# Four-layer cross attention: second scores for the last layer's rows too, and two of their four exponentials placed in layer 0's step

## The chip, the cores and the metric

The kernel runs on one core of a Trainium2 chip. The metric is the time of one execution in microseconds (us), as the device measures it. PE is the matmul engine (PEld its weight loads), DVE the vector engine, ACT the scalar engine, POOL the GpSimd engine, SP the engine that issues most DMAs. Each runs its own instruction list in order; they meet at semaphores.

## The reference

x has 64 batches of 128 queries and 160 channels; the context of a batch has 77 tokens of 256 channels. Four cross attention layers with 20 heads of 8 channels follow each other; each ends in an output projection and a residual. Here all layers attend over all 77 tokens as the context's text, and the second and fourth add a branch for the last four "image" tokens. Only the last layer is touched by the change:

```
# layer 3; NUM_TOKENS = 4, so 73 text tokens and 4 image tokens
text_ehs = encoder_hidden_states[:, :-NUM_TOKENS]
ip_ehs = encoder_hidden_states[:, -NUM_TOKENS:]
scores_t = jnp.einsum('bhsd,bhtd->bhst', q, k_t) * attn_scale
probs_t = jax.nn.softmax(scores_t, axis=-1)
text_out = jnp.einsum('bhst,bhtd->bhsd', probs_t, v_t)
qsem = jnp.einsum('bhst,bte->bhse', probs_t, text_ehs)   # _l2norm of it, then
sem = jnp.einsum('bhse,bne->bhsn', qsem, ip_n)           # products with the image tokens
probs_ip = jax.nn.softmax(attn_scores + SEM_SCALE * sem, axis=-1)
out = (text_out + IP_SCALE * ip_out) @ W_out + b_out + residual
```

So the last layer needs its text probabilities twice: transposed (tokens on partitions) as a matmul operand, and as they are (queries on partitions) for the norm of `qsem` and its products, which the kernel gets from a Gram matrix of the context.

## The kernel before, in words

A **cell** is one layer of one batch. Cells are numbered c; layer(c) = c mod 4 and batch(c) = c // 4 - c mod 4, so neighbouring cells belong to different batches and do not depend on each other. Time is cut into **steps** t: each engine has a function `step(k, t)` (PE L925, ACT L1095, DVE L1334, POOL L1442, SP L598), and the order of the calls in it is the order of its instruction list. The steps repeat with period 4 (one batch) but for extra work every second or 24th step. I call them step 0 to step 3 by t mod 4; in step 3 the first scores of a layer 3 cell are made.

A cell c passes through these stages:

- Step c, PE `scores` (L770): first scores with queries on partitions, in the four PSUM banks of `ps_s`. A head group has 32 rows of the array (24 channels and up to 6 rows for the maxima), so four of these matmuls work in four row groups of the array.
- Step c, DVE `top_of` (L1177): the maximum of each head, into `top`.
- Layers 0 to 2: PE `turn_top` (L834) transposes `top`. For cells 16 to 247 ACT copies it to `top_t` (L1050) and SP issues four DMAs (`move_top`, L594) that put it into spare rows of `q_sb`; for the others DVE adds it (`add_top`, L1168). In step c + 1 PE makes the **second scores** (`exponents`, L804), transposed and with the maximum taken off, and ACT takes their exponential (`exps`, L1065) into `p_t`.
- Layer 3: DVE takes the maxima off (`less_top`, L1192) into `probs`, ACT exponentiates in place in four parts (`text_exps`, L1073), and in step c + 1 PE transposes the 14 pieces of `probs` (`turn`, L820), which ACT copies to `p_t` (L1063). POOL sets the image columns of `probs` to 0 before (`clear`, L1390) and to 1 after (`mark`, L1396).
- Step c + 2: PE `product` (L848) and `turn_back` (L881), DVE `results` (L1230, L1238), which the next step's `turn_out` (L904) waits for. Then in step c + 3 (layer 3: c + 7) the output projection: `project_out` (L915) with the first 128 channels, `project_rest` (L920) with the other 32. DVE `new_x` (L1328, L1330) adds bias and residual when `project_rest` is done.
- Layer 3 alone: Gram products on PE (`gram_wave`, L868, L873) in steps 1 and 2, `weigh` on DVE (L1217), and some twenty small DVE operations (`image_step`), most of them in step 0 and at its end.

Three details of order matter below.

In PE's step 1 to 3 `project_rest` sits inside `exponents`, in the two places where the fourth row group has nothing to do. In step 0 (cell t - 1 is of layer 3) it stands alone, before `turn_top`:

```
if out(t):
    project_out(k, t)
    if not topped(t - 1):
        project_rest(k, t, 0)
        project_rest(k, t, 1)
```

DVE's step 0 is: `top_of` x4, small operations 3 to 7, `new_x` (waits for `project_rest`), small operations 8 to 11, `results`, small operations 12 to 18. Then come the four `top_of` of step 1, and PE's `turn_top` of step 1 waits for these.

POOL builds `k_blocks` (L1408) of a cell once the second scores of the cell three before it are done. SP issues in order: `place_values` (L577, waits for ACT's copy of the values), `move_top`, `next_x` (L531), `store` (L537).

Before the loop the weights are loaded (`KEYS_IN`, `QUERIES_IN` on ACT's queue, then 16 small mask DMAs; contexts, x, `VALUES_IN`, the rest on SP's), and PE starts on the first values only when the query weights are in order.

## Time and profile before

| | |
|---|---|
| runs (us) | 2092.51, 2096.82, 2095.51; median 2095.51 |
| profiled execution (us) | 2092.44; its span from first to last instruction 2090.6 |
| granted PE clock, mean | 0.983 |
| PE busy | 2017.5 us, 97% |
| DVE busy | 1482.3 us, 71% |
| ACT busy | 1109.5 us, 53% |
| POOL busy | 460.5 us, 22% |

The profile is that of one execution, 1.8 us more than its span long. Times in the timelines count from the first instruction. The busy shares are means over the whole span; what an engine waits for in one step is only seen in the timeline of that step. Note that an f32 matmul leaves two records and a transpose one, so a count of 28 stands for 14 matmuls of second scores.

### The profile page before, as it was taken

How to read it: one execution, taken by the hardware profiler on the slowest of the kernel's cores; microseconds unless marked ns; L12 is line 12 of the kernel's file. 1: busy time of each engine (PE TensorE's matmuls, PEld its weight loads, DVE VectorE, ACT ScalarE, POOL GpSimd, SP SyncE). 2: the span in 40 equal slices, each digit the busy share in tenths (PEclk: the TensorE clock that was granted, in tenths of full speed). 3: DMA queues.
4: the chain of work that ended last, by engine and by line, in shares of the span. 5: the costliest groups of instructions: out<-in, count | busy, mean ns of one | idle time of the engine just before them, and what ended most of it. 6: DMA issues, size and time to landing. Idle time of an engine off the chain costs nothing.

```text
span 2090.6 us, 69512 instructions
## 1 busy us (share of the span) xinstructions
PE 2017.5 (97%) x26906; PEld 1725.8 (83%) x26906; DVE 1482.3 (71%) x4466; ACT 1109.5 (53%) x2907; POOL 460.5 (22%) x872
## 2 busy tenths in 40 slices
PE   5899999999999999999999999999999999999975
PEld 3688888888888888888888888888888888888764
DVE  3367777777777777777777777777777777777754
ACT  1355555555555555555555555555555555555431
POOL 1121222222122122222212222222221222222110
PEclk9999999999999999999999999999999999999986
DMA  4112111211211211111111111211112111121000
GB/s 113 55 41 56 47 49 50 54 47 44 55 48 42 56 47 53 47 51 51 43 56 48 48 51 46 54 46 53 49 43 56 47 49 50 47 54 29 24 9 5
DMA packets 107429, 100.28 MB, mean 48 GB/s; under 512 B 41880, under 2 KB 83872, under 8 KB 107104
## 3 DMA queue, kind: packets, MB, share of 16 engines
q1 hardware_dynamic: 105888, 94.37, 16.7%
q8 instruction: 217, 3.56, 0.7%
q10 hardware_dynamic: 1216, 1.47, 0.2%
q14 instruction: 108, 0.88, 0.1%
HBM read 34.13 MB, written 5.41 MB: 19 GB/s over the span
## 4 chain that ended last, share of the span: by engine, by line
PE 94%; DVE 2%; issue 2%; DMA 1%; ACT 0%; ACTq 0%; SPq 0%; POOLq 0%; DVEq 0%; POOL 0%
PE ps_s L770 12%; PE ps_c L848 12%; PE ps_s L804 9%; PE ps_c L915 8%; PE ps_k L672 6%; PE ps_k L868 6%; PE ps_q L749 5%; PE ps_c L904 5%; PE ps_s L820 5%; PE ps_k L697 5%; PE ps_k L873 4%; PE ps_c L881 4%; PE ps_c L920 3%; PE ps_k L700 2%; PE ps_q L834 2%
## 5 line engine op out<-in xcount | busy, mean ns | idle before, releaser
L1177 DVE TENSOR_REDUCE top<-ps_s 128x6 f32<-128x462 f32 (+3 forms) x1024 | 510.8, 543 | 36.5 <-PE ps_s L770 35.4
L1065 ACT ACTIVATE p_t<-ps_s 116x512 f32<-116x512 f32 (+1 forms) x768 | 376.0, 544 | 83.7 <-PE ps_s L804 76.7
L770 PE MATMUL ps_s<-k_blocks,q_sb 32*128 32x231 f32 (+1 forms) x3584 | 318.1, 375 | 1.9 <-ACT p_t L1065 1.9
L848 PE MATMUL ps_c<-p_t,v_rows 116*27 116x128 f32 (+1 forms) x7168 | 279.6, 278 | 6.0 <-ACT p_t L1065 3.5
L1408 POOL TENSOR_TENSOR k_blocks<-k_sb,mask_k 128x231 f32<-128x231 f32 x384 | 211.8, 573 | 265.7 <-PE ps_s L804 243.3
L1217 DVE TENSOR_TENSOR weighted<-ps_k,probs 128x462 f32<-128x462 f32 (+1 forms) x256 | 142.1, 555 | 172.3 <-PE ps_k L873 170.3
L770 PEld LDWEIGHTS ps_s<-k_blocks,q_sb 32*128 32x128 f32 x3584 | 214.1, 184 | 45.1 <-issue 7.9
L848 PEld LDWEIGHTS ps_c<-p_t,v_rows 116*27 116x27 f32 (+1 forms) x7168 | 208.8, 106 | 40.8 <-issue 16.3
L804 PE MATMUL ps_s<-q_sb,k_blocks 32*116 32x128 f32 (+1 forms) x5376 | 221.7, 284 | 8.7 <-DVE probs L1192 8.2
L1093 ACT ACTIVATE o_t<-ps_c 128x256 f32<-128x256 f32 x256 | 98.1, 383 | 238.4 <-PE ps_c L904 173.3
L1417 POOL TENSOR_TENSOR weighted<-weighted 128x720 f32<-128x720 f32 x64 | 92.7, 1449 | 595.3 <-DVE weighted L1217 595.3
L804 PEld LDWEIGHTS ps_s<-q_sb,k_blocks 32*116 32x116 f32 (+1 forms) x5376 | 183.0, 176 | 35.7 <-issue 18.9
L868 PE MATMUL ps_k<-gram,p_t 116*128 116x154 f32 x896 | 197.7, 302 | 4.8 <-DVE weighted L1217 4.6
L915 PE MATMUL ps_c<-o_t,wo_lead 128*128 128x128 f32 x1024 | 183.6, 302 | 2.4 <-ACT o_t L1093 2.4
L915 PEld LDWEIGHTS ps_c<-o_t,wo_lead 128*128 128x128 f32 x1024 | 134.7, 191 | 54.4 <-issue 50.4
L672 PE MATMUL ps_k<-context,wk 128*128 128x154 f32 (+1 forms) x1024 | 156.8, 296 | 9.2 <-POOL wk L516 8.7
L873 PE MATMUL ps_k<-gram,p_t 115*128 115x115 f32 (+1 forms) x896 | 165.3, 265 | 0.0
L920 PE MATMUL ps_c<-o_t,wo_tail 32*128 32x128 f32 x1024 | 163.8, 279 | 0.0
L1078 ACT ACTIVATE u_sb<-ps_c 128x256 f32<-128x256 f32 x256 | 98.1, 383 | 120.7 <-PE ps_c L848 120.7
L1230 DVE RECIPROCAL recip<-ps_c 128x21 f32<-128x21 f32 x256 | 75.6, 295 | 119.1 <-PE ps_c L881 115.0
L672 PEld LDWEIGHTS ps_k<-context,wk 128*128 128x128 f32 x1024 | 140.8, 192 | 9.6 <-POOL wk L516 8.7
L873 PEld LDWEIGHTS ps_k<-gram,p_t 115*128 115x128 f32 x896 | 146.1, 192 | 0.0
(118 smaller groups left out, 3653.4 us busy)
## 6 DMA issues: line engine op xcount, KB each, us to landing
v_rows<-v_img SPq DMA_DIRECT2D x128, 227.4 KB
context<-in_ctx SPq DMA_DIRECT2D x64, 336.0 KB, 3.0
q_sb<-top_t SPq DMA_DIRECT2D x522, 6.0 KB
v_rows<-v_img SPq DMA_DIRECT2D x64, 115.2 KB
v_rows<-v_img SPq DMA_DIRECT2D x64, 112.2 KB
v_rep<-v_dram SPq DMA_DIRECT2D x64, 50.0 KB
gram<-g_img SPq DMA_DIRECT2D x64, 46.3 KB
q_sb<-top_t SPq DMA_DIRECT2D x174, 2.0 KB
```

The lines of the kernel that those rows point to most:

```text
L672: ins = pe.matmul(o[:, :, 0:n], w_rows(wk, l, kt, m, 128), cx_pair(p, kt, 0, n), start=kt == 0, stop=kt == 1)
L770: ins = pe.matmul(ps_s[:, z * 512 + j * GT:z * 512 + j * GT + n], q_sb[c % 3][lo:lo + QUAD, j * S:(j + 1) * S], k_blocks[c % 3][lo:lo + QU ...
L804: ins = pe.matmul(ps_s[0:n, to:to + S], k_blocks[c % 3][lo:lo + QUAD, col:col + n], q_sb[c % 3][lo:lo + QUAD, j * S:(j + 1) * S], start=Tr ...
L848: ins = pe.matmul(ps_c[t % 2][32 * (g % 4):32 * (g % 4) + UC, g // 4 * S:(g // 4 + 1) * S], v_rows[b % NC][0:n, v:v + UC], p_t[c % 3][0:n, ...
L868: pe.matmul(ps_k[:, to:to + 2 * T], p_t[c % 3][0:n, at:at + S], gram[b % NX][0:n, 0:2 * T], start=j == 0, stop=False, skip_group_check=True)
L873: ins = pe.matmul(ps_k[:, to:to + m], p_t[c % 3][0:n, at:at + S], gram[b % NX][0:n, 2 * T:2 * T + m], start=False, stop=True, skip_group_c ...
L915: pe.matmul(ps_c[(t - LAG) % 2][:, j * S:(j + 1) * S], o_rows(wo_lead, l, j), o_t[:, 0:S], start=j == 0, stop=False, skip_group_check=True)
L920: ins = pe.matmul(ps_c[(t - LAG) % 2][:, j * S:(j + 1) * S], o_rows(wo_tail, l, j)[TAIL:LEAD, :], o_t[TAIL:LEAD, S:2 * S], start=False, st ...
L1065: act.activation(to, source, ACT.Exp, scale=SCALE).then_inc(p_ready, 1)
L1177: dve.tensor_reduce(top_at(c, z), s.rearrange("p (h t) -> p h t", t=T)[:, :, 0:n], AX.X, ALU.max).then_inc(s_top, 1)
L1217: dve.tensor_tensor(weighted[:, lo * T:hi * T], ps_k[:, 0:(hi - lo) * T], probs[:, lo * T:hi * T], ALU.mult).then_inc(w_ready, 1)
L1408: pool.tensor_tensor(k_blocks[c % 3][:, j * GT:(j + 1) * GT].rearrange("p (h t) -> p h t", t=T), keys_of(l, b // 2)[:, at:at + T].unsqueez ...
```

## The change

- The last layer's cells get second scores like the others: `topped` is now true for them, so `turn_top`, the copy to `top_t`, the four DMAs (now 7 rows each instead of 6 or 2, and up to the last cell) and `exponents` run for layer 3; `turn` and the plain copies (L1063) are gone.
- So that image tokens count as 0 in them, row 30 of each row group holds 1 on the query side and -1e15 on the image keys' side (`unit`, `far`, `barred`, `minus_ip`). `clear` and `mark` on POOL are gone; `probs` holds 1 in its image columns from the start.
- `project_rest` of step 0 goes into `exponents` as in the other steps.
- Of the four `text_exps`, the third moves from step 3 behind step 0's copy of the products, the fourth from the end of step 3 to the end of step 0.
- At the start the loads are issued in another order (key weights first on SP, masks first on ACT's queue, then query weights, then the output weights), and PE and ACT handle the first values before they wait for the query and output weights.

```diff
-MOVED = (16, 248)
+OUT = -1e15
+MOVED = (16, 4 * B + 16)
 def topped(c):
-    return exists(c) and layer(c) != L - 1
+    return exists(c)
@@ sync, move_top
-                    lo, m = QUAD * z + GD, heads_in(z)
+                    lo, m = QUAD * z + GD, GB + 1 - GD
@@ tensor, exponents
-                            if j == kind == 0 and not topped(c + 1):
+                            if j == kind == 0 and ip(c + 1):
                                 bank_read(k, c + 1, z)
+                            if j == kind == 0 and ip(c) and not exists(c + 1):
+                                bank_read(k, c, z)
...
-            def turn(k, c):
-
-                pe.wait_ge(p_clear, raised(k, ip, c))
...
-                            ins = pe.transpose(ps_s[0:n, to:to + S], probs[:, at:at + n], ident[:, :])
-                    ins.then_inc(e_psum, 1)
@@ tensor, step
-                if k is None and t == -1:
+                if t == -1:
+                    pe.wait_ge(ld_v, N_LD_V)
+                    values(k, t)
+                    values_rest(k, t)
                     pe.wait_ge(w_order, 2 * len(RUNS))
-                    pe.wait_ge(ld_v, N_LD_V)
-                    pe.wait_ge(setup, N_SET + 2)
+                    pe.wait_ge(ld_o, N_LD_O)
+                    pe.wait_ge(setup, N_SET + 3)
...
                 if exists(t - 1):
-                    second(k, t - 1)
+                    exponents(k, t - 1)
@@ scalar, exps
-                if ip(c):
-                    act.activation(to, source, ACT.Copy).then_inc(p_ready, 1)
-                else:
-                    act.activation(to, source, ACT.Exp, scale=SCALE).then_inc(p_ready, 1)
+                act.activation(to, source, ACT.Exp, scale=SCALE).then_inc(p_ready, 1)
@@ scalar, step
                 if exists(t - 2):
                     products(k, t - 2)
                 if ip(t):
-                    for i in range(1, 3):
-                        text_exps(k, t, i)
+                    text_exps(k, t, 1)
+                if ip(t - 1):
+                    text_exps(k, t - 1, 2)
...
-                if ip(t):
-                    text_exps(k, t, 3)
+                if ip(t - 1):
+                    text_exps(k, t - 1, 3)
@@ vector, weigh
-                    dve.wait_ge(p_marked, raised(k, ip, c))
+                    dve.wait_ge(x_exp, raised(k, ip, c, per=4))
@@ gpsimd, step
-                if ip(t):
-                    clear(k, t)
                 if exists(t + 1):
                     keys(k, t + 1)
-                if ip(t - 1):
-                    mark(k, t - 1)
```

PE's list in a step 0, before: from step 0's `turn_out` on.

```order
L904 MATMUL ps_c<-ident,o_sb 128x128 x2
L749 MATMUL ps_q<-x_work,wq_lead 128x128 x2
L848 MATMUL ps_c<-p_t,v_rows 27x128 x14
L915 MATMUL ps_c<-o_t,wo_lead 128x128 x2
L920 MATMUL ps_c<-o_t,wo_tail 128x128 x2
L834 MATMUL ps_q<-ident,top 128x128
L820 MATMUL ps_s<-ident,probs 116x128
L820 MATMUL ps_s<-ident,probs 115x128
```

The same place in the changed kernel (L895 is the former L904, L839 the former L848, L906 L915, L825 L834, L815 L804, L911 L920, L872 L881).

```order
L895 MATMUL ps_c<-ident,o_sb 128x128 x2
L758 MATMUL ps_q<-x_work,wq_lead 128x128 x2
L839 MATMUL ps_c<-p_t,v_rows 27x128 x14
L906 MATMUL ps_c<-o_t,wo_lead 128x128 x2
L825 MATMUL ps_q<-ident,top 128x128
L815 MATMUL ps_s<-q_sb,k_blocks 116x128 x4
L815 MATMUL ps_s<-q_sb,k_blocks 115x128 x4
L815 MATMUL ps_s<-q_sb,k_blocks 116x128 x3
L911 MATMUL ps_c<-o_t,wo_tail 128x128
L815 MATMUL ps_s<-q_sb,k_blocks 115x128 x3
L911 MATMUL ps_c<-o_t,wo_tail 128x128
L872 MATMUL ps_c<-ident,u_sb 128x128 x2
```

The 14 transposes are replaced, and the last part of the output projection, on which `new_x` waits, has moved from ahead of `turn_top` to the end of the second scores.

DVE's list in step 0, in the changed kernel; it is the same before: the end of `top_of`, small operations 3 to 7, `new_x`, small operations 8 to 11, `results`, operation 12.

```order
L1177 TENSOR_REDUCE top<-ps_s 128x6 x3
L1273 TENSOR_SCALAR rs_i<-rs_x 128x24
L1276 TENSOR_SCALAR rs_y<-rs_i 128x24
L1280 SCALAR_TENSOR_TENSOR rs_t<-rs_x,rs_y 128x24
L1283 TENSOR_TENSOR rs_u<-rs_t,rs_y 128x24
L1285 SCALAR_TENSOR_TENSOR rs_y<-rs_u,rs_y 128x24
L1328 SCALAR_TENSOR_TENSOR x_work<-ps_c,bias,x_work 128x128
L1330 SCALAR_TENSOR_TENSOR x_work<-ps_c,bias,x_work 32x128
L1280 SCALAR_TENSOR_TENSOR rs_t<-rs_x,rs_y 128x24
L1283 TENSOR_TENSOR rs_u<-rs_t,rs_y 128x24
```

Nothing moved here: `new_x` still stands between the two pieces of the small operations.

SP's list from step 3 to step 0 in the changed kernel: the new `move_top` of step 3 is the four DMAs of the first row's eight that come last.

```order
L601 DMA q_sb<-top_t 7x2x128 x8
L544 DMA out_x<-x_out 80x128
L544 DMA out_x<-x_out 48x128
L544 DMA out_x<-x_out 32x128
L584 DMA v_rows<-v_img 77x756
L584 DMA v_rows<-v_img 39x756
L584 DMA v_rows<-v_img 38x756
L584 DMA v_rows<-v_img 77x756
L601 DMA q_sb<-top_t 7x2x128 x4
```

The store of x and the placing of the values now stand behind four more DMAs, and the `move_top` of step 0 stands behind all of them.

## Rows read from the trace of the kernel before

**Rows 1.** One stretch: length, busy time by engine, PE clock, DMA share, GB/s.
```profile
1000.00:1500.00 500.00, 500.00 (x6844) 430.39 (x6843) 368.85 (x1099) 281.64 (x742) 114.62 (x214) 1.00 0.18 50
```

**Rows 2.** Timeline of PE, steps 3 to 1: start, length, instructions, [idle before].
```profile
1041.71 0.71 PE L915 MATMUL ps_c<-o_t,wo_lead 128*128 128x128 f32 x4
1042.26 0.92 PE L697 MATMUL ps_k<-wv,context 128*77 128x224 f32 x4
...
1043.50 0.81 PE L804 MATMUL ps_s<-q_sb,k_blocks 32*116 32x128 f32 x19
...
1044.58 0.44 PE L881 MATMUL ps_c<-ident,u_sb 128*128 128x128 f32 x2
...
1049.17 0.71 PE L915 MATMUL ps_c<-o_t,wo_lead 128*128 128x128 f32 x4
1049.82 0.71 PE L920 MATMUL ps_c<-o_t,wo_tail 32*128 32x128 f32 x4
1050.45 0.33 PE L834 MATMUL ps_q<-ident,top 128*128 128x128 f32 x1
1050.62 1.69 PE L820 MATMUL ps_s<-ident,probs 128*116 128x128 f32 x14
1052.15 0.38 PE L881 MATMUL ps_c<-ident,u_sb 128*128 128x128 f32 x2
...
1057.22 0.31 PE L834 MATMUL ps_q<-ident,top 128*128 128x128 f32 x1
```

**Rows 3.** Timeline of DVE in the same steps.
```profile
1044.79 0.35 DVE L1328 SCALAR_TENSOR_TENSOR x_work<-ps_c,bias,x_in 128x128 f32<-128x128 f32 x1 [0.63 <-PE ps_c L920]
...
1050.56 0.35 DVE L1328 SCALAR_TENSOR_TENSOR x_work<-ps_c,bias,x_work 128x128 f32<-128x128 f32 x1 [0.24 <-PE ps_c L920]
...
1052.57 0.29 DVE L1230 RECIPROCAL recip<-ps_c 128x21 f32<-128x21 f32 x1 [0.42 <-PE ps_c L881]
...
1053.14 0.17 DVE L1283 TENSOR_TENSOR rs_u<-rs_t,rs_y 128x24 f32<-128x24 f32 x1
1053.35 0.46 DVE L1285 SCALAR_TENSOR_TENSOR rs_y<-rs_u,rs_y 128x24 f32<-128x24 f32 x1
...
1055.11 1.95 DVE L1177 TENSOR_REDUCE top<-ps_s 128x2 f32<-128x154 f32 x4
```

**Rows 4.** Groups of DVE from 125 to 1950 us: one L1223 per batch.
```profile
L1223 DVE TENSOR_REDUCE q_n<-weighted 128x20 f32<-128x740 f32 x59 | 53.9, 914 | 0.0
```

**Rows 5.** Timeline of POOL: the key blocks made during step 0's end.
```profile
1052.67 1.10 POOL L1408 TENSOR_TENSOR k_blocks<-k_sb,mask_k 128x231 f32<-128x231 f32 x2
```

**Rows 6.** Timeline of DVE near 1945 us, a batch whose step 0 has no `keys`.
```profile
1944.51 0.34 DVE L1328 SCALAR_TENSOR_TENSOR x_work<-ps_c,bias,x_work 128x128 f32<-128x128 f32 x1
...
1945.26 0.42 DVE L1280 SCALAR_TENSOR_TENSOR rs_t<-rs_x,rs_y 128x24 f32<-128x24 f32 x1
1945.71 0.50 DVE L1283 TENSOR_TENSOR rs_u<-rs_t,rs_y 128x24 f32<-128x24 f32 x1
```

**Rows 7.** Timeline of PE in that batch, step 1.
```profile
1947.40 0.44 PE L904 MATMUL ps_c<-ident,o_sb 128*128 128x128 f32 x2 [0.85 <-DVE o_sb L1238]
...
1950.95 0.33 PE L834 MATMUL ps_q<-ident,top 128*128 128x128 f32 x1 [0.61 <-DVE top L1177]
```

**Rows 8.** Timeline of SP's issues in step 0.
```profile
1047.07 3.45 SPq L577 DMA_DIRECT2D v_rows<-v_img  x4
1051.12 3.09 SPq L594 DMA_DIRECT2D q_sb<-top_t  x4
```

**Rows 9.** The page, part 6: issues, KB each, median us from issue to landing.
```profile
x_in<-in_x SPq DMA_DIRECT2D x64, 40.0 KB, 1.8
```

**Rows 10.** The chain that ended last, at the start: start, length, what.
```profile
10.44 7.28 DMA pick<-in_ident
...
31.81 5.19 DMA v_rows<-v_img
```

**Rows 11.** Timeline of PE at the last cell's transposes.
```profile
2053.24 3.21 PE L820 MATMUL ps_s<-ident,probs 128*116 128x128 f32 x14 [4.05 <-DVE probs L1192]
```

More of the change, by code:

```diff
@@ L31 @@
 GD = GH * D
+GB = GD + 6
 QUAD = 32
@@ L380, in build @@
         ld_v = sem("ld_v")
+        ld_o = sem("ld_o")
         ld_k = sem("ld_k")
@@ L616, in step @@
                     store(k, t - 1)
+            for tile, src in KEYS_IN:
+                sp.dma_start(tile, src).then_inc(ld_k, 16)
             for b in range(2):
@@ L807, in exponents @@
                                 ins.then_inc(e_psum, 1)
-            def turn(k, c):
-                pe.wait_ge(p_clear, raised(k, ip, c))
-                if not exists(c + 1):
-                    pe.wait_ge(s_sub, raised(k, ip, c, per=4))
-                for i, z in enumerate(BANKS):
-                    pe.wait_ge(x_exp, raised(k, ip, c - 1, per=4, more=i + 1))
-                    for j in range(groups_in(z)):
-                        for kind in range(2):
-                            n, at, _ = chunk(kind, 2 * z + j)
-                            to = z * 512 + (2 * j + kind) * S
-                            ins = pe.transpose(ps_s[0:n, to:to + S], probs[:, at:at + n], ident[:, :])
-                    ins.then_inc(e_psum, 1)
-            def second(k, c):
-                if ip(c):
-                    turn(k, c)
-                else:
-                    exponents(k, c)
             def turn_top(k, c):
@@ L954, in step @@
                         project_rest(k, t, 1)
-                if e_values(t):
+                if e_values(t) and t > 0:
                     values(k, t)
@@ L972, in step @@
                     image(k, t)
-                if e_values(t):
+                if e_values(t) and t > 0:
                     values_rest(k, t)
@@ L980, in _ @@
         def _(act):
[L981 to L985 removed]
+            act.wait_ge(set_mask, 5)
+            act.dma_start(mask_k[GB:128:QUAD, :], unit[:, :]).then_inc(ld_mask, 16)
+            act.dma_start(barred[GB:128:QUAD, :], far[:, :]).then_inc(ld_mask, 16)
             for r in range(4):
@@ L992, in _ @@
                     act.dma_start(to, source).then_inc(ld_mask, 16)
-            act.wait_ge(setup, N_SET + 2)
+            for tile, src in QUERIES_IN:
+                act.dma_start(tile, src).then_inc(ld_q, 16)
+            for tile, src in OUTPUT_IN:
+                act.dma_start(tile, src).then_inc(ld_o, 16)
+            act.wait_ge(setup, N_SET + 3)
             def keys(k, t):
@@ L1046, in tops @@
                 act.wait_ge(top_psum, raised(k, topped, c))
-                i = (c - 1 if moved(c - 1) else c - 2) % 3
-                if moved(c - 1) or moved(c - 2):
-                    act.wait_ge(top_ready[i], raised(k, MOVED_IN[i], c - 1, per=64, first=0))
+                last = next((u for u in range(c - 1, c - 5, -1) if moved(u)), None)
+                if last is not None:
+                    act.wait_ge(top_ready[last % 3], raised(k, MOVED_IN[last % 3], last, per=64, first=0))
                 act.activation(top_t[:, :], ps_q[:, 2 * S:3 * S], ACT.Copy).then_inc(top_evac, 1)
@@ L1095, in step @@
             def step(k, t):
+                if t == -1:
+                    values(k, t)
+                    values_rest(k, t)
                 if ip(out_step(t)):
@@ L1123, in step @@
                     keys(k, t)
-                if e_values(t):
+                if e_values(t) and t > 0:
                     values_rest(k, t)
-                if ip(t):
-                    text_exps(k, t, 3)
+                if ip(t - 1):
+                    text_exps(k, t - 1, 3)
             run(act, step)
@@ L1132, in _ @@
         def _(dve):
-            for tile in (mask_k, pick):
-                dve.memset(tile[:, :], 0.0).then_inc(set_mask, 1)
+            for tile, value in ((mask_k, 0.0), (pick, 0.0), (barred, 0.0), (unit, 1.0), (far, OUT)):
+                dve.memset(tile[:, :], value).then_inc(set_mask, 1)
             for i, semaphore in enumerate(primed):
@@ L1141, in _ @@
             dve.memset(ones[:, :], 1.0).then_inc(setup, 1)
+            for tile in top:
+                dve.memset(tile[:, GB:128:QUAD], 1.0).then_inc(setup, 1)
             for i in range(GH):
@@ L1374, in _ @@
         def _(pool):
-            for tile in (wk, wkip, probs, no_ip, ip_six):
-                pool.memset(tile[:, :], 0.0).then_inc(setup_pool, 1)
+            for tile, value in ((wk, 0.0), (wkip, 0.0), (probs, 1.0), (no_ip, 0.0), (ip_six, 0.0)):
+                pool.memset(tile[:, :], value).then_inc(setup_pool, 1)
             pool.wait_ge(setup_pool, N_SET_POOL)
@@ L1381, in _ @@
             pool.wait_ge(setup, N_SET)
-            def text_only(ap):
-                return ap.rearrange("p (h t) -> p h t", t=T)[:, :, TXT:T]
-            def clear(k, c):
-                pool.wait_ge(w_ready, raised(k, ip, c - 1, per=4))
-                z = no_ip[:, :].rearrange("p (h t) -> p h t", t=NIP)
-                pool.tensor_tensor(text_only(probs[:, 0:H * T]), z, z, ALU.mult).then_inc(p_clear, 1)
-            def mark(k, c):
-                pool.wait_ge(e_psum, raised(k, exists, c, per=4))
-                one = ones[:, 0:H * NIP].rearrange("p (h t) -> p h t", t=NIP)
-                pool.tensor_tensor(text_only(probs[:, 0:H * T]), one, one, ALU.mult).then_inc(p_marked, 1)
             def keys(k, c):
```

35 lines of the change are left out of this document (16 added, 19 removed).

## The prediction

> **What bounds the kernel now.** I read a stretch of the middle first, then the timeline of PE over one batch, then DVE, POOL, ACT and SP beside it. In the stretch PE is busy for all of its 500 us at full clock, DVE for 369 us [rows 1]. So PE's instruction list is the bound, and anything taken out of it is time, if nothing else then ends last. The timeline shows how near DVE is. In step 1 PE's `turn_top` starts at 1057.22 [rows 2]; the four reductions it waits for begin at 1055.11 and take 1.95 us, so they end at 1057.06 [rows 3]. That leaves 0.16 us, of which I leave 0.06 for the signal from DVE to PE. DVE is second by 0.1 us per batch at this one place, in spite of its 74%.
>
> Where does DVE's time in step 0 go? It waits 0.24 us for the output projection at 1050.56 (`new_x`), then 0.42 us for `turn_back` at 1052.57 (`results`), and from there on it works without a gap until the reductions of step 1 are done [rows 3].
>
> **The change in PE's list.** Step 0: the 14 transposes take 1050.62 to 1052.15, 1.53 us; they go. `project_rest` alone: from L915 at 1049.17 to `turn_top` at 1050.45 are 1.28 us, while in step 3, where it is not there, L915 at 1041.71 is followed after 0.55 us; so 0.73 us go. Second scores with the projection inside take 1043.50 to 1044.58, 1.08 us; they come in [all rows 2]. Step 3: one more `turn_top`, 0.2 us (1050.45 to 1050.62, rounded up). Net: 1.53 + 0.73 - 1.08 - 0.2 = 0.98 us less PE work per batch. There are 59 batches in the steady part [rows 4]: 58 us, if PE alone counted.
>
> The Trainium skill (TensorE: Matmul & The Clock Gate, "Back-to-back issue gap") speaks against the exchange: it gives about 81 ns per 128-column matmul in a sustained stream, so 32 passes would take 2.6 us where the 14 transposes would take 1.1, an estimate from that page. The trace says otherwise for this shape: 32 records in 1.08 us are 34 ns each, 14 transposes in 1.53 us are 109 ns each [rows 2]; the four row groups work side by side. The sum goes by the rows.
>
> **What comes late instead.** The step that decides is that `project_rest` ends later. Before, `new_x` starts at 1050.56. After: step 3 is 0.2 longer, so L915 of step 0 starts at 1049.37, `turn_top` at 1049.92, the second scores at 1050.12. The projection's last matmul is the last of that block, and `new_x` starts 1.29 us after the block does (1043.50 to 1044.79) [rows 2, 3]: at 1051.41, 0.85 us later than before. DVE stands at `new_x` for that time (0.24 before, about 0.9 after), and everything behind it in DVE's list moves: small operations, `results`, more small operations, and the reductions of step 1.
>
> From `new_x` to PE's `turn_top` of step 1 are 6.66 us before (1050.56 to 1057.22) [rows 2, 3]. Of these 0.42 are the wait for `turn_back`, which is now long done, and 0.10 the slack named above. DVE's own chain is 6.14 us. So `turn_top` of step 1 starts at 1051.41 + 6.14 = 1057.55. Before it was 1057.22: **each batch gets 0.33 us longer, not 0.98 shorter**. PE would have been ready at 1057.22 - 0.98 = 1056.24, and stands for 1.3 us per batch, at that `turn_top`, partly already at `turn_out` and at the first scores of step 1. After step 1 DVE catches up (its next `new_x` waits for PE again), so this does not add up within a batch.
>
> The trace holds one such batch. Near 1945 us step 0 has no `keys`, so PE is early, and DVE does `new_x` late: PE waits 0.85 us at `turn_out` and 0.61 us at `turn_top` [rows 7]. There the chain from `new_x` to `turn_top` is 1944.51 to 1950.95, 6.44 us [rows 6, 7]. It is longer than 6.14 because POOL's key blocks lie beside two small DVE operations, which take 0.42 and 0.50 us instead of the usual 0.17 [rows 3, 6]; in the usual batch they lie beside one (0.46 us at 1053.35, while POOL works from 1052.67 for 1.10) [rows 3, 5]. In the changed kernel POOL starts when the second scores are done, so its blocks lie beside `new_x` and the first small operation behind it: again one, I take 6.14. The bounds are 5.85 (none, 0.29 less) and 6.44 (two): 0.04 to 0.63 us per batch. The Trainium skill (SBUF — State Buffer, "Who interferes with whom") says that DVE with two SBUF inputs and a GpSimd operation that reads SBUF exclude each other for a whole instruction. The slow rows agree with that, 0.42 to 0.50 us against 0.17.
>
> **Edits that I cost at nothing.** ACT: the copy of the maxima in step 3 is made while PE's second scores of that step run, ahead of their exponentials. Two of the four `text_exps` move into step 0; what needs them is `weigh` in step 1, and ACT is idle for over two fifths of the time [rows 1]. If that cover went, the exponentials of step 0 would be late, and with them the first scores of step 1, where PE has the 1.3 us to spare. POOL loses two operations and is idle most of the time [rows 1]. SP: `turn_top` of step 3 starts at 1043.50; in step 0 the issues begin 0.67 us behind it (1050.45 to 1051.12), and I add 0.3 because ACT copies values first: 1044.5. Four issues take 3.09 us [rows 2, 8], to 1047.6; the last starts near 1046.8 and, at a transfer's 1.8 us [rows 9], lands by 1048.6, and the second scores want it at 1050.12: 1.5 us of cover. Behind it the store (three issues, by the queue's rate of 0.8 each at most 2.4) and the values (3.45) [rows 8] leave SP free at 1053.5 at the latest; the maxima of layer 0 are then issued until 1056.6 and land by 1057.6, for second scores at 1057.75. Cover 0.15 us at that latest, more if the smaller stores issue faster. If either is late, PE waits for that much.
>
> **Start and end.** At the start the mask DMA that everything waits for lands 7.28 us after its issue, behind the query weights, and the first product waits for the values' placing, 5.19 us after its last issue [rows 10]. With masks and values ahead of the rest I take 4 us off; bounds 0 and 8. At the end PE waits 4.05 us for the last cell's exponent arguments and then transposes for 3.21 [rows 11]. Now the maxima are turned and copied (0.67), moved (3.09 and up to 1.8 - 0.8 behind it) and the second scores take perhaps 2.1 (twice 1.08): about 3 us longer. Three earlier cells of layer 3 near the end gain about 1 us each. Together 0, bounds -6 and +6.
>
> **The sum.** 2092.4 (the profiled execution) + 59 x 0.33 (19.5) - 4 + 0 = 2108. The median of the runs shown is 3 us above the profiled one, so I forecast 2111, rounded to 2110, for the median: slower by 0.7%. A difference under 0.2% (4 us) can't be told from none with this kernel.
>
> **The rivals.**
> - *PE's saving comes through.* This is faster: 2092.4 - 58 - 4 + 3 = 2033. For it speaks that PE is busy all the time and DVE at 74% [rows 1]. It needs DVE's step 1 reductions done by 1056.2, a chain from `new_x` of 4.8 us instead of 6.14, or `new_x` starting at 1050.1; against it speaks the wait in rows 7. A tenth.
> - *DVE's chain is a little shorter than I think*, by the bound of 5.85 and a start gain of 8: 2092.4 + 2 - 8 + 3 = 2089, about no change. An eighth.
> - *Transfers late.* If SP's order costs more than its cover, by 1 us per batch, the lateness of step 3's maxima goes straight into `new_x`: 59 us more, 2170. The range of issue times is against it, 8 in 100.
> - *Second scores one after another.* Were the 28 passes to run at the transposes' 109 ns, they would take 3.05 us instead of 1.08 [rows 2] and put 2.0 more on `new_x`: 2110 + 118 = 2228. By the page on TensorE quoted above the direction would be this. The rows of layers 0 to 2 refute it, 1 in 100.
>
> **How the numbers follow.** The forecast has 69 in 100. Its own bounds (0.04 to 0.63 per batch are -17 and +18, start and end ±4 and ±6, not all together) give 2088 to 2132. I reach down to 2084 for the second rival; the first and the late transfers stay outside. Faster by over 0.2%: the first rival and a third of the second, 0.14. Within: 0.12. Slower: 0.74.
>
> **What would show it.** In the changed profile: no L1063 and no transposes of `probs`; 28 more records of second scores per batch on PE; DVE's wait before L1328 in step 0 near 0.9 us and none before L1230; PE idle before `turn_top`, put down to the reductions, 0.5 us or more in every batch, where the page now has almost none; PE busy about 94 to 95%; a batch 0.33 us longer. I am wrong if PE is still without idle time in the middle, if it waits for DMAs into `q_sb`, or if the wait before L1328 did not grow.

## The result, and the profile after

| | before | changed |
|---|---|---|
| runs (us) | 2092.51 to 2096.82, 4 runs, median 2094.92 | 2115.38 to 2128.51, 4 runs, median 2122.95 |
| profiled execution (us) | 2092.44 | 2120.95 (span 2119.2) |
| granted PE clock, mean | 0.983 | 0.981 |

The ratio is 1.0134, with a 95% interval of 1.0104 to 1.0164: slower by 1.3%, 28 us. The forecast was 2110, with a range of 2084 to 2132, which holds 2123.

The changed kernel's page, part 1 and the shares of the chain that ended last, by engine:

```profile
PE 1995.2 (94%) x27866; PEld 1685.1 (80%) x27866; DVE 1477.4 (70%) x4462; ACT 1121.0 (53%) x2979; POOL 425.3 (20%) x744
...
PE 68%; SPq 11%; DVE 11%; issue 5%; DMA 3%; ACT 1%; ACTq 0%; POOL 0%; DVEq 0%; POOLq 0%
```

The stretch of [rows 1] in the changed kernel:

```profile
1000.00:1500.00 500.00, 484.88 (x6965) 412.02 (x6965) 363.47 (x1085) 279.72 (x747) 104.85 (x182) 1.00 0.19 50
```

PE was busy for all 500 us and now stands for 15.1. Who keeps it waiting is in the list of PE's waits (what waits, for whom, us in total, times, longest):

```profile
PE ps_q L825 <- DVE top L1177: 52.6, 69, 3.3
PE ps_s L815 <- DMA q_sb<-top_t: 14.8, 19, 4.7
```

Before there was no wait of the second kind. Lines have shifted: `turn_top` is L825 (L834 before), second scores L815 (L804), first scores L779 (L770), `turn_out` L895 (L904), `project_rest` L911 (L920), the last `turn_back` L872. One batch on PE, step 0 and the place of step 1 that answers to the end of [rows 2]:

```profile
999.17 0.71 PE L906 MATMUL ps_c<-o_t,wo_lead 128*128 128x128 f32 x4
999.72 0.27 PE L825 MATMUL ps_q<-ident,top 128*128 128x128 f32 x1
999.92 0.81 PE L815 MATMUL ps_s<-q_sb,k_blocks 32*116 32x128 f32 x19
...
1001.01 0.44 PE L872 MATMUL ps_c<-ident,u_sb 128*128 128x128 f32 x2
1001.28 1.16 PE L681 MATMUL ps_k<-context,wk 128*128 128x146 f32 x8
1002.37 1.05 PE L779 MATMUL ps_s<-k_blocks,q_sb 32*128 32x231 f32 x12
...
1003.82 0.44 PE L895 MATMUL ps_c<-ident,o_sb 128*128 128x128 f32 x2
...
1007.37 0.33 PE L825 MATMUL ps_q<-ident,top 128*128 128x128 f32 x1 [0.60 <-DVE top L1177]
1008.26 0.81 PE L815 MATMUL ps_s<-q_sb,k_blocks 32*116 32x128 f32 x19 [0.56 <-DMA q_sb<-top_t]
```

DVE beside it, to compare with [rows 3]:

```profile
1001.21 0.35 DVE L1328 SCALAR_TENSOR_TENSOR x_work<-ps_c,bias,x_work 128x128 f32<-128x128 f32 x1 [0.90 <-PE ps_c L911]
1001.58 0.36 DVE L1330 SCALAR_TENSOR_TENSOR x_work<-ps_c,bias,x_work 32x128 f32<-32x128 f32 x1
1001.97 0.45 DVE L1280 SCALAR_TENSOR_TENSOR rs_t<-rs_x,rs_y 128x24 f32<-128x24 f32 x1
...
1003.11 0.29 DVE L1230 RECIPROCAL recip<-ps_c 128x21 f32<-128x21 f32 x1
...
1005.37 1.95 DVE L1177 TENSOR_REDUCE top<-ps_s 128x2 f32<-128x154 f32 x4
```

And SP's issues:

```profile
999.26 3.23 SPq L584 DMA_DIRECT2D v_rows<-v_img  x4
1002.54 3.73 SPq L601 DMA_DIRECT2D q_sb<-top_t  x4
1006.31 1.57 SPq L538 DMA_DIRECT2D x_in<-in_x  x3
```

Two things are read here. DVE waits 0.90 us for `new_x` and nowhere else until PE needs it at 1007.37: from 1001.21 that are 6.16 us, and PE stands 0.60 for it. Then PE stands again, for the maxima of the cell of step 0: their issues end at 1006.27, and they have landed at 1008.26.

A useful ruler is the distance between two starts of L1223, which runs once per batch. Before, it was 30.37 to 30.43 us in most batches, and 32.30 in every sixth, which holds the work done once for the image tokens of six batches. In the changed kernel it is 30.66 (32.50 in every sixth) where no transfer is late, and mostly 30.9 to 32.1 in the 18 batches where one is, 34.70 at most; all 18 are at the second scores of step 1. From the first L1223 to the 58th are 1750.03 us before and 1779.39 now, 29.4 more; the start up to the first L1223 is 2.0 shorter (149.52 against 151.53), the end from the 58th to the last 1.2 longer.

### The profile page after: what moved, and what is told of

It reads as the page before. It is cut to its first block, busy times and chain, and to the rows that moved or that the text cites. A ratio compares the mean times of both kernels' runs of the same rounds, so it can differ in the third digit from the quotient of the medians.

```text
span 2119.2 us, 71731 instructions
## 1 busy us (share of the span) xinstructions
PE 1995.2 (94%) x27866; PEld 1685.1 (80%) x27866; DVE 1477.4 (70%) x4462; ACT 1121.0 (53%) x2979; POOL 425.3 (20%) x744
## 3 DMA queue, kind: packets, MB, share of 16 engines
q10 hardware_dynamic: 1920, 1.09, 0.3%
## 4 chain that ended last, share of the span: by engine, by line
PE 68%; SPq 11%; DVE 11%; issue 5%; DMA 3%; ACT 1%; ACTq 0%; POOL 0%; DVEq 0%; POOLq 0%
PE ps_s L815 11%; PE ps_s L779 9%; PE ps_c L839 8%; SPq L601 6%; PE ps_c L906 5%; PE ps_k L859 5%; PE ps_k L706 4%; PE ps_k L864 4%; PE ps_q L758 4%; PE ps_k L681 3%; PE ps_c L895 3%; DVE top L1177 3%; SPq L584 3%; PE ps_c L872 3%; DMA q_sb<-top_t 3%
## 5 line engine op out<-in xcount | busy, mean ns | idle before, releaser
L1058 ACT ACTIVATE p_t<-ps_s 116x512 f32<-116x512 f32 (+1 forms) x1024 | 501.4, 544 | 102.6 <-PE ps_s L815 97.5
L779 PE MATMUL ps_s<-k_blocks,q_sb 32*128 32x231 f32 (+1 forms) x3584 | 337.5, 376 | 2.8 <-ACT p_t L1058 2.3
L815 PE MATMUL ps_s<-q_sb,k_blocks 32*116 32x128 f32 (+1 forms) x7168 | 297.6, 285 | 16.9 <-DMA q_sb<-top_t 14.8
L815 PEld LDWEIGHTS ps_s<-q_sb,k_blocks 32*116 32x116 f32 (+1 forms) x7168 | 245.9, 177 | 57.3 <-issue 29.8
L839 PE MATMUL ps_c<-p_t,v_rows 116*27 116x128 f32 (+1 forms) x7168 | 281.3, 279 | 6.9 <-ACT p_t L1058 6.9
L779 PEld LDWEIGHTS ps_s<-k_blocks,q_sb 32*128 32x128 f32 x3584 | 231.4, 185 | 47.4 <-issue 8.2
L839 PEld LDWEIGHTS ps_c<-p_t,v_rows 116*27 116x27 f32 (+1 forms) x7168 | 209.8, 107 | 42.3 <-issue 19.8
L906 PE MATMUL ps_c<-o_t,wo_lead 128*128 128x128 f32 x1024 | 183.8, 303 | 2.4 <-ACT o_t L1086 2.4
L906 PEld LDWEIGHTS ps_c<-o_t,wo_lead 128*128 128x128 f32 x1024 | 135.0, 192 | 54.4 <-issue 50.5
L1046 ACT ACTIVATE top_t<-ps_q 128x128 f32<-128x128 f32 x246 | 67.4, 274 | 194.4 <-PE ps_q L825 150.2
L911 PE MATMUL ps_c<-o_t,wo_tail 32*128 32x128 f32 x1024 | 157.7, 273 | 0.0
L1393 POOL TENSOR_TENSOR k_blocks<-k_last,mask_k 128x231 f32<-128x231 f32 x128 | 70.7, 573 | 415.8 <-PE ps_s L815 415.8
```

The costliest lines, as they stand in the source:

```text
L779: ins = pe.matmul(ps_s[:, z * 512 + j * GT:z * 512 + j * GT + n], q_sb[c % 3][lo:lo + QUAD, j * S:(j + 1) * S], k_blocks[c % 3][lo:lo + QU ...
L815: ins = pe.matmul(ps_s[0:n, to:to + S], k_blocks[c % 3][lo:lo + QUAD, col:col + n], q_sb[c % 3][lo:lo + QUAD, j * S:(j + 1) * S], start=Tr ...
L839: ins = pe.matmul(ps_c[t % 2][32 * (g % 4):32 * (g % 4) + UC, g // 4 * S:(g // 4 + 1) * S], v_rows[b % NC][0:n, v:v + UC], p_t[c % 3][0:n, ...
L906: pe.matmul(ps_c[(t - LAG) % 2][:, j * S:(j + 1) * S], o_rows(wo_lead, l, j), o_t[:, 0:S], start=j == 0, stop=False, skip_group_check=True)
L911: ins = pe.matmul(ps_c[(t - LAG) % 2][:, j * S:(j + 1) * S], o_rows(wo_tail, l, j)[TAIL:LEAD, :], o_t[TAIL:LEAD, S:2 * S], start=False, st ...
L1058: act.activation(to, source, ACT.Exp, scale=SCALE).then_inc(p_ready, 1)
```

## The experiments

All times as the median of the runs, with the ratio to the kernel before and its 95% interval. "Batch" is the distance of L1223 in an undisturbed batch that isn't a sixth one, "late" PE's waits for moved maxima (times), both from the profiled run (the last cell's wait counts as one, where it has moved maxima).

| run | us | ratio | batch | late |
|---|---|---|---|---|
| changed kernel | 2122.95 | 1.0134 (1.0104 to 1.0164) | 30.66 | 19 |
| e1_proj_alone | 2116.84 | 1.0091 (1.0074 to 1.0108) | 30.51 | 19 |
| e2_sp_order | 2114.72 | 1.0082 (1.0052 to 1.0113) | 30.66 | 7 |
| e3_proj_sp | 2115.18 | 1.0101 (1.0050 to 1.0151) | 30.51 | 21 |
| e4_dve_sp | 2065.25 | 0.9848 (0.9822 to 0.9873) | 29.73 | 21 |
| e5_half_exps | 2053.59 | 0.9795 (0.9772 to 0.9818) | 29.52 | 23 |
| e6_dve_only | 2096.90 | 1.0002 (0.9988 to 1.0015) | from 30.2 up | 54 |
| e7_tail | 2068.70 | 0.9871 (0.9851 to 0.9891) | 29.73 | 17 |
| e8_act_dma | 2050.09 | 0.9780 (0.9756 to 0.9803) | 29.73 | 2 |
| e9_texps_back | 2131.71 | 1.0163 (1.0130 to 1.0195) | 30.66 | 16 |
| e10_before_orders | 2097.02 | 0.9998 (0.9982 to 1.0014) | 30.37 to 30.43 | 0 |
| e11_best | 2054.83 | 0.9800 (0.9774 to 0.9825) | 29.73 | 1 |
| e12_act_only | 2108.00 | 1.0064 (1.0040 to 1.0088) | 30.66 | 1 |

### Putting the projection back (e1, e3), SP's order (e2)

e1_proj_alone, in the steps and in the second scores of the changed kernel:

```diff
-                                if out(t):
+                                if out(t) and not ip(c):
                                     project_rest(k, t, kind)
...
-                    if not topped(t - 1):
+                    if ip(t - 1) or not exists(t - 1):
                         project_rest(k, t, 0)
                         project_rest(k, t, 1)
```

> Edit: the changed kernel, but in step 0 `project_rest` runs alone ahead of `turn_top` again, as before the change, and the second scores of layer 3 run without it. Theory 1 (the late projection): `new_x` starts 0.85 us earlier in its step, DVE no longer waits 0.90 us for it, the chain of DVE from `new_x` to `turn_top` of step 1 (6.16 us) is no longer the bound, and a batch takes about 30.1 us instead of 30.66; 2075 us if the transfers are late as little as a few tenths of a us per batch, at most 2085. Theory 2 (SP's queue: the maxima that step 0 moves stand behind the store and the values and arrive late): the projection is not what costs, the waits of PE's second scores in step 0 for their maxima (14.8 us in all) grow as PE gets earlier, and the time stays at 2105 to 2120.

e2_sp_order, in SP's step:

```diff
+                if t % 4 == 0 and moved(t):
+                    move_top(k, t)
                 if e_values(t - 1):
                     place_values(k, t - 1)
...
-                if moved(t):
+                if t % 4 != 0 and moved(t):
                     move_top(k, t)
```

> Edit: the changed kernel, but in step 0 SP issues the move of the maxima (`move_top`) ahead of the placing of values (`place_values`); the other steps stay. Theory 1 (late projection, 0.26 us per batch): this stays, so every batch takes 30.66 us, and only what PE waits for the maxima goes: 14.8 us of waits and what follows from them, 2105 to 2110. Theory 2 (the lateness of SP's transfers is what costs): the waits go and with them nearly all of the loss, 2095 or less. Rival: the values, now behind the maxima, come late in turn, and PE waits for them at the products of the next step: no change, 2120.

e3_proj_sp has both edits.

> Edit: both of the two before, the projection alone ahead of `turn_top` in step 0 and the maxima ahead of the values in SP's order. If both causes stand side by side: a batch 30.1 us, no waits for the maxima, 2070 us (2065 to 2078). If the order on SP makes no difference once the projection is early: as the run with the projection alone. If only the order counts: as the run with the order alone.

e1 and e3 missed the 2075 and 2070 that I expected. In e1 DVE's timeline shows `new_x` early again, with its wait of 0.24, and the maxima of step 1 done at 1064.83:

```profile
1058.72 0.35 DVE L1328 SCALAR_TENSOR_TENSOR x_work<-ps_c,bias,x_work 128x128 f32<-128x128 f32 x1 [0.24 <-PE ps_c L911]
...
1062.88 1.95 DVE L1177 TENSOR_REDUCE top<-ps_s 128x2 f32<-128x154 f32 x4
```

PE in the same batch comes to `turn_top` at 1065.41, 0.6 us later, and waits for nothing:

```profile
1058.87 1.14 PE L815 MATMUL ps_s<-q_sb,k_blocks 32*116 32x128 f32 x28
1059.94 0.44 PE L872 MATMUL ps_c<-ident,u_sb 128*128 128x128 f32 x2
...
1065.41 0.31 PE L825 MATMUL ps_q<-ident,top 128*128 128x128 f32 x1
```

So the wait for DVE is gone, and an undisturbed batch takes 30.51, not 30.1: PE's own list now binds. The old one (30.40) less the transposes (1.53), with second scores (1.07) and one `turn_top` (0.2) is 30.14; 0.37 more are missing in that sum, see e5. The projection inside saves PE 0.78 us (30.51 to 29.73, e4), but with it DVE's chain binds at 30.66, so as placed here it gains nothing. The second scores take 1.07 us alone and 1.09 with the projection inside (999.92 to 1001.01): the projection's tail costs nothing there. The Trainium skill (TensorE: Matmul & The Clock Gate, "Why this matters for your kernels") says that matmuls of 32 rows in distinct row groups run concurrently; the trace agrees, 28 records in 1.07 us are 38 ns each.

The time of e1 is the one that Theory 2 gave (2105 to 2120), and its sign is there too: the waits for moved maxima grow from 14.8 to 17.8 us. From the first L1223 to the 58th e1 needs 23.4 us more than the kernel before; 0.11 in each of the 57 batches are 6 of them, the rest goes with the late transfers. So both theories hold a part.

e2 removed 12 of the 19 late waits and left the undisturbed batch at 30.66: lateness is not all of the loss. From the first L1223 to the 58th it needs 1766.87 us, 12.5 less than the changed kernel. Its profiled run (2105.06) meets the forecast of 2105 to 2110, its median of 2114.72 lies above it.

e3 is as e1, with 21 late waits. SP's order does not remove the lateness there, it moves it: none of the waits in the middle of e2, e3 and e4 is for the maxima of step 0 any more, and 18 of e3's 21 and 19 of e4's 21 are for those of steps 1 and 2, which now stand behind the values.

### The chain on DVE (e4), and what stands behind it (e6)

e4_dve_sp has e2's order on SP, and on DVE:

```diff
                 if ip(t - 5):
-                    image_branch(k, t - 5, 3, 8)
+                    image_branch(k, t - 5, 3, 12)
                 if out(t) and not ip(out_step(t)):
                     new_x(k, t)
-                if ip(t - 5):
-                    image_branch(k, t - 5, 8, 12)
```

> Edit: the changed kernel with its projection inside the second scores, SP's order as in the run before this, and on DVE the four small operations of the image branch that stand behind `new_x` put in front of it, where DVE waits 0.90 us. Theory 1 in its narrow form (what binds is the length of DVE's list from `new_x` to the reductions of step 1, not the place of the projection on PE): the chain shrinks from 6.16 to about 5.3 us, PE's `turn_top` of step 1 waits for it by less than 0.5 us, a batch takes 29.9 us, 2062 us (2055 to 2072). Rival: the four operations wait for something that is itself late, or hold DVE when `new_x` is ready: 2090 or more.

e6_dve_only has this edit alone.

> Edit: the changed kernel with DVE's order alone (the four small operations ahead of `new_x`), SP as in the changed kernel. If DVE's chain is the cost and SP's order only shifts which transfers are late: 2065 to 2075, as with both. If SP's order carries part of the gain of 57 us: 2085 or more, with waits of PE for its maxima in most batches, since PE is 0.9 us earlier.

Same work on every engine, with four small operations of DVE put into its 0.90 us wait: 2065 instead of 2115 (e2). With it PE is bound by its own list, 29.73 us per batch. This shows the mechanism that the forecast rested on: the changed kernel's undisturbed batch is set by DVE from `new_x` to the maxima of step 1, not by PE.

Without SP's order the same edit gives 2096.9. Its waits of PE:

```profile
PE ps_s L815 <- DMA q_sb<-top_t: 47.5, 54, 4.7
PE ps_q L825 <- DVE top L1177: 16.3, 10, 3.3
```

SP's issues and PE in one batch of e6 (PE's row comes from a view that ends at 1000.00, so it counts 8 of the 19 records):

```profile
991.11 3.23 SPq L584 DMA_DIRECT2D v_rows<-v_img  x4
994.39 3.72 SPq L601 DMA_DIRECT2D q_sb<-top_t  x4
998.15 1.37 SPq L538 DMA_DIRECT2D x_in<-in_x  x3
```

```profile
999.75 0.49 PE L815 MATMUL ps_s<-q_sb,k_blocks 32*116 32x128 f32 x8 [1.21 <-DMA q_sb<-top_t]
```

The moving of step 0's maxima stands behind the values, ends its issues at 998.11 and has landed 1.64 us later. So the bounds are nested: below DVE's chain (30.66) lies SP's list (30.2 and more), and below that PE's (29.73).

### Fewer issues on SP (e8, e12)

e8_act_dma is e4_dve_sp with `next_x` and `store` taken from SP and put at the end of ACT's step, and the last `store` left out of SP's end:

```diff
                 if ip(t - 1):
                     text_exps(k, t - 1, 3)
+                if t % 4 == 1 and 1 <= (t + 7) // 4 < B:
+                    next_x(k, (t + 7) // 4, t - 1)
+                if ip(out_step(t)):
+                    store(k, t)
```

> Edit: e4_dve_sp, with the loads of x (end of step 1) and the stores (end of step 2) issued by ACT instead of SP, so that SP has 6 of its some 33 issues per batch less. If the late transfers (20 waits of 0.16 to 1.77 us there) come from SP's full list: they go, every batch takes 29.73 us, and with what they trigger some 20 us less, 2045 to 2055. Rival: ACT's issues (1.3 us each time) delay its copies and exponentials, whose slack on the way to PE is small: 2070 or more. Second rival: the transfers are late by the DMA rings, whichever engine issues: no change.

e12_act_only has only this; DVE's order and SP's are the changed kernel's.

> Edit: the changed kernel, with the loads of x and the stores issued by ACT as in e8_act_dma, and nothing else: DVE's list is the changed kernel's. This sizes the late transfers alone. If PE's lost time is DVE's chain (0.26 us per batch) plus what the late transfers add on top (about 14 us in the profiled run): every batch takes 30.66 us, PE has no wait for its maxima up to the last cell, and the time is 2104 (2098 to 2110). If the transfers were late because PE's order brings them late, whichever engine issues: batches of 31 us and more stay, 2118.

PE's waits in e8, and PE in the stretch of [rows 1]:

```profile
PE ps_q L822 <- DVE top L1190: 15.6, 9, 3.3
...
PE ps_s L812 <- DMA q_sb<-top_t: 5.2, 2, 4.8
```

```profile
1000.00:1500.00 500.00, 500.00 (x7260) 427.70 (x7255) 374.43 (x1129) 287.31 (x773) 109.28 (x189) 1.00 0.20 53
```

Both came out as expected. e8 beats the kernel before by 2.2%, 46 us, and is the fastest of all that ran. The Trainium skill (DMA: Bandwidth & Descriptors, "Issuing engines are not separate DMA queues") says that issuing from several engines saves only the time on the sequencer, usually small. The trace agrees that this is what is saved. In the 54 batches of the middle the maxima of step 0 land as long behind the end of their last issue as before (median 1.33 us in the changed kernel and in e12, up to 2.79 and 2.86, by the trace's landing events), while that end lies 3.22 us ahead of PE's being ready for them in e12, against 1.61 in the changed kernel. Here the time saved is not small, for SP's list of issues was what came late.

e12 takes the loss apart. From the first L1223 to the 58th it needs 1765.11 us, 15.08 more than before, which is 0.265 per batch: DVE's chain alone. The changed kernel's 29.36 are these 15.1, and 14.3 that go with late transfers: 10.1 are the 18 waits themselves, about 2.6 the lower clock behind one of them (last section), and the other 1.6 are not assigned.

### What is missing of PE's saving (e5)

e5_half_exps is e4_dve_sp with the last layer's exponentials of second scores cut in half (half of them are left out):

```diff
                 n = groups_in(z) * 2 * S
+                if ip(c) and c > 3:
+                    n //= 2
```

> Edit: the run with DVE's and SP's order (e4_dve_sp), and in every cell of the last layer but the first the four exponentials of step 0 do half of their columns (this leaves out half of the exponentials of that layer's second scores). Question: PE was busy throughout with the projection alone too, and a batch took 30.51 us there and 29.73 here, where my sum of PE's list gives 29.43 (30.41 - 0.98). The missing 0.3 us lie in the first scores of step 0, which take 1.32 us instead of 0.99. Theory A: they take a bank of scores as soon as ACT's exponentials have read it, and run at ACT's pace (1.96 us for four, the last done 0.3 us after PE wants it), which the profile counts as a busy PE. Then halved exponentials bring the first scores of step 0 to 0.99 us and a batch to 29.40 us: 20 us less than e4_dve_sp, 2045. Rival B: the first scores are longer because of their operands' place or a clash on PE, not because of ACT: 1.32 us stay, and the time stays at 2065.

In the kernel before, ACT's four copies in step 0 end at 1053.05, ahead of the first scores, which take 0.99 us (1053.45 to 1054.44); ACT's row and PE's:

```profile
1051.04 2.01 ACT L1063 ACTIVATE p_t<-ps_s 116x256 f32<-116x256 f32 x4
```

```profile
1053.45 0.67 PE L770 MATMUL ps_s<-k_blocks,q_sb 32*128 32x231 f32 x8
...
1054.44 0.44 PE L904 MATMUL ps_c<-ident,o_sb 128*128 128x128 f32 x2
```

ACT and PE in step 0 of e8 (as in e4; first scores 1031.77 to 1033.09, 1.32 us):

```profile
1030.10 1.96 ACT L1067 ACTIVATE p_t<-ps_s 116x256 f32<-116x256 f32 x4 [0.39 <-PE ps_s L812]
```

```profile
1029.32 0.81 PE L812 MATMUL ps_s<-q_sb,k_blocks 32*116 32x128 f32 x19
...
1031.77 1.05 PE L776 MATMUL ps_s<-k_blocks,q_sb 32*128 32x231 f32 x12
...
1033.09 0.44 PE L892 MATMUL ps_c<-ident,o_sb 128*128 128x128 f32 x2
```

The same in e5 (first scores 1030.90 to 1031.89, 0.99 us):

```profile
1029.22 1.32 ACT L1062 ACTIVATE p_t<-ps_s 116x128 f32<-116x128 f32 x4 [0.39 <-PE ps_s L817]
```

```profile
1028.45 0.81 PE L817 MATMUL ps_s<-q_sb,k_blocks 32*116 32x128 f32 x19
...
1030.90 0.67 PE L781 MATMUL ps_s<-k_blocks,q_sb 32*128 32x231 f32 x8
...
1031.89 0.44 PE L897 MATMUL ps_c<-ident,o_sb 128*128 128x128 f32 x2
```

These first scores open PE's step 1: they are the ones that the prediction names in its section on edits at nothing. In e8 ACT's four exponentials end at 1032.06, 0.3 us after PE has begun the first scores, which overwrite the banks that they read; in e5 they end at 1030.54, ahead of them. The first scores fall from 1.32 to 0.99 us, as theory A has it, and no idle time is shown in either. Single records show where the time goes. Four of these matmuls, one for each row group, start together in e5 (1030.90 to 1030.92) and before (1053.45 to 1053.48). In e8 two start at 1031.77 and 1031.78 and the other two only at 1032.11 and 1032.12, 0.05 us after ACT's last exponential has ended. A batch of e5 takes 29.52 us, 0.21 less than e4 and not the 0.33 that the first scores give back, and the median is 2053.6 where 2045 was expected; what takes the other 0.12 was not tried.

### The moved exponentials (e9), the control (e10), the end (e7, e11)

e9_texps_back, on the changed kernel, in ACT's step:

```diff
                     text_exps(k, t, 1)
-                if ip(t - 1):
-                    text_exps(k, t - 1, 2)
+                    text_exps(k, t, 2)
...
-                if ip(t - 1):
-                    text_exps(k, t - 1, 3)
+                if ip(t):
+                    text_exps(k, t, 3)
```

> Edit: the changed kernel with the two exponentials that the change moved (`text_exps` 2 and 3) back in step 3, as before the change. My prediction costed their move at nothing; the runs so far say that ACT's place in step 0 matters at one point, where the first scores follow ACT's exponentials. If the move costs nothing either way (DVE's chain binds the batch at 30.66 us): 2117 to 2123, the same as the changed kernel. Rival, the move helps: in step 3 the exponential behind the copy of the products comes ahead of the copy of the maxima and delays it by up to 0.5 us, and with it SP's late moves: 2130 to 2150, with more waits for maxima. Rival, the move hurts (the last one delays ACT at the start of step 1): 2110 or less.

A batch stays at 30.66 and the late waits at 16: the move costs and gives nothing in the steady part. The median is 9 us higher, with intervals that overlap (6 us by the ratios, as the kernel before also ran slower beside e9). It lies above the 2117 to 2123 of the forecast, in the range of the first rival, but that rival's sign, more waits for maxima, is not there. In the profiled run the difference lies in the last batches, where the granted clock is lower. One stretch of the end, in the changed kernel:

```profile
2060.00:2080.00 20.00, 12.21 (x106) 9.60 (x106) 12.97 (x42) 4.27 (x12) 2.10 (x3) 0.91 0.01 2
```

and in e9:

```profile
2060.00:2080.00 20.00, 18.73 (x112) 15.18 (x113) 5.15 (x19) 4.17 (x11) 1.10 (x2) 0.50 0.01 3
```

e10_before_orders is the kernel before, with e8's ACT issues and DVE order.

> Control: the kernel before the change, with the orders of e8_act_dma that it can have: the loads of x and the stores issued by ACT, and the four small operations ahead of `new_x` on DVE. If the gain of e8_act_dma (45 us under the kernel before) comes from PE's shorter list, which the orders only let through, nothing is to be had here: PE's list is 30.41 us per batch: 2090 to 2098. If the orders bring the gain by themselves: 2050 to 2070. If they harm here, since `new_x` comes later behind the four operations: 2100 or more.

The same time as before, with the same batches. So the orders bring nothing of themselves; they let PE's shorter list through.

e7_tail and e11_best are e4 and e8 with `MOVED = (16, 248)`.

> Edit: e4_dve_sp with the old end of the cells whose maxima are moved by DMA (248 instead of 272), so the last six batches' end adds them on PE as before. Expected: the end's 4.7 us wait for the last cell's maxima goes, and the adding puts work back: 3 to 5 us less, 2061. Rival: the added products and DVE's work on them cost as much: 2065.

> Edit: e8_act_dma with the old end of the moved maxima (248). In the profile of e7_tail the last cell came 9.3 us nearer to the one before it, and two batches ahead of it took 2.7 and 1.0 us longer. If these add up as there: 3 to 7 us less than e8_act_dma, 2043 to 2047. Rival: as the medians of e4_dve_sp and e7_tail say, nothing: 2050.

No gain: 2068.7 against 2065.3, 2054.8 against 2050.1. In e11 the last cell comes 22.12 us after the one before it instead of 26.76 in e8, which is the 4.8 us wait for its maxima. But the cell before the last takes 35.09 instead of 26.39, at the lower clock, and the batch in which the maxima are first added again takes 32.45 instead of 29.73. Where the end's low clock falls moves a run by more than the edit is worth; whether the edit would gain at equal clock stays open.

## Why the prediction was right, and where it was wrong

**DVE's chain: right.** `new_x` starts 1.29 us after the second scores of step 0 (999.92 to 1001.21), waits 0.90 instead of [rows 3]'s 0.24, no wait is left before L1230, and the chain to `turn_top` takes 6.16 us where I worked out 6.14. One slow small operation (0.45 us), as taken. Of the 0.33 us per batch 0.265 came (e12): 15.1 us instead of 19.5. e4 shows that this chain is what binds: with it shortened, PE's own list of 29.73 does.

**SP's cover: wrong, and the largest error.** I gave step 0's maxima 0.15 us of cover at the latest, with issues until 1056.6 and landing by 1057.6, in the batch of [rows 2]. The issues ended as forecast: 1006.27, which is 1056.3 there (the batches stand 50.0 apart, 999.17 for 1049.17). That was luck between terms: the four issues took 3.73 us and not 3.09, and the values and the store less than I gave them. But I let the maxima land 1.0 us behind the end of the last issue (1.8 from an issue's start, less 0.8), and no landing of step 0 was that quick: in 54 batches of the middle it is 1.14 us at least, 1.33 in the median and 2.79 at most, 1.95 in the batch shown. And the issues end at different times, from 0.20 us after PE is ready to 3.62 before, 1.61 before in the median. So the cover was 0.22 us in the median, near the 0.15 that I gave, but I treated one batch's rows as every batch's. It spreads from -1.34 to 2.37, and in 18 batches PE had to wait. The term "transfers late" stood among the rivals with 1 us in every batch and 8 in 100, and at nothing in the sum; it came as 14.3 us in all, 0.25 per batch on average, beside the chain. What I had named as a sign of being wrong, that PE waits for DMAs into `q_sb`, is there. The Trainium skill (SBUF — State Buffer, "The DMA setup-cost knee") gives a roughly fixed 2 us to every transfer, mostly for its completion; counted from the start of the last issue the trace agrees, with 2.12 us in the median. The cover of step 3's maxima, forecast as 1.5 us, held: it is 1.36 in the median and 0.01 at least, and none of the 18 waits is there.

**PE's net saving of 0.98 us: wrong by a third.** It did not decide the forecast, but the first rival. Measured on e4 and e8, where PE binds, a batch takes 29.73 instead of 30.40: 0.67. The step that failed is "Edits that I cost at nothing", on ACT: it names late first scores of step 1 as a danger, but covers them with the 1.3 us that PE has to spare, and these are gone as soon as PE binds. Second scores end 0.44 us sooner behind their start than the transposes did (1.09 for 1.53), and ACT's four exponentials take 1.96 us, about what the copies took (2.01). Before, ACT ended 0.4 us ahead of the first scores; now 0.3 behind their start, and these take 1.32 instead of 0.99 us (e5). The rival's 2033 with 59 times the missing 0.31 added is 2051; e8 has 2050.

**Start and end.** The start gained 2.0 us up to the first L1223 where I took 4. The end lost 1.2 where I took 0, inside its bounds. The last cell's wait grew as told: 4.71 us for its maxima instead of 4.05 for the exponent arguments, behind 3.32 for the reductions. The last L1223 comes 26.62 us after the one before it instead of 22.35, 4.3 more where about 3 were forecast.

```profile
2076.77 0.47 PE L825 MATMUL ps_q<-ident,top 128*128 128x128 f32 x1 [3.32 <-DVE top L1177]
2081.95 2.06 PE L815 MATMUL ps_s<-q_sb,k_blocks 32*116 32x128 f32 x28 [4.71 <-DMA q_sb<-top_t]
```

**The sum** again, for the profiled run: 15.1 (chain) + 14.3 (late transfers) - 2.0 (start) + 1.2 (end) = 28.6, against 2120.95 - 2092.44 = 28.5. The forecast had 19.5 + 0 - 4 + 0 = 15.5. So the direction came for the reason given, but half of the loss came from a term that stood at nothing. The range held the result because of the bounds of the chain and of start and end; late transfers it left outside, and that 14 us of them still fit in was luck.

## What to carry to other kernels

When work leaves the bounding engine, list for each other engine and queue how late its result may be, in order, and price the second and the third as carefully as the first: here three bounds lay within 1 us of each other in a batch of 30, and taking one away alone (e6) gave 26 of the 73 us between the changed kernel and e8. Where the moved step only delays what waits in order behind it, move the independent small operations ahead of the wait: four of them were worth 50 us beside the new order on SP (e2 to e4), and 26 without it (e6). A cover of a few tenths of a us, worked out from one batch, is none: look at how far issues and landings spread over all batches. And a matmul that waits in PE's queue for a bank can count as busy, so compare the same group's length in two places before trusting 100% busy.

## What was not expected of the hardware

- First scores that follow ACT's reading of the same banks are stretched from 0.99 to 1.32 us with no idle time in PE's rows; with ACT's work halved the stretch is gone (e5).
- A single long wait of PE was sometimes followed by a lower granted clock. After 1.39 us of waiting for maxima, at 724.98 in the changed kernel, these stretches stand:

```profile
700.00:724.00 24.00, 22.92 (x329) 19.31 (x328) 18.67 (x58) 13.85 (x37) 5.36 (x9) 1.00 0.16 43
725.00:735.00 10.00, 10.00 (x108) 8.74 (x109) 4.06 (x10) 3.55 (x9) 1.10 (x2) 0.68 0.24 64
735.00:740.00 5.00, 5.00 (x72) 4.35 (x71) 3.34 (x9) 2.44 (x6) 0.84 (x1) 1.00 0.03 6
```

The mean of 0.68 is a time at the lower level (1.2 GHz, 0.5) and a rest at the full one (2.4 GHz); PE is busy for the 10 us and does 108 records in them, where the five behind hold 72. That batch took 34.70 us. So a late transfer can cost more than its wait. The length of the wait alone does not tell when: after 1.21 us at 1165.64 the batch took 32.10, without such a jump; in e6 waits of 1.84, 2.04 and 2.01 us were followed by a low stretch and one of 2.35 (at 1340.57) was not; in e9 one of 0.95 (at 1632.44) was. In e8, which has no long wait in the steady part, the clock stays at its upper level there, and no batch but the sixth ones is over 30.3.
- Taking 6 issues of a batch from SP and giving them to ACT cost ACT nothing that reached PE: the batch stayed at 29.73.
